# Attention value sums copied from their PSUM bank to SBUF, normalized there a slot later

## The edit

When a block's value sums are complete, VectorE copies bank 4 to a new SBUF tile `avc` (128x512, f32), two slots after the block's last one. The next block's first value matmul waits for this copy and for ScalarE's Ln (which reads bank 5), and no longer for the multiply. ScalarE's Exp(-ln) moves to the slot after the Ln, behind that slot's exponential of scores; the multiply reads `avc` and moves from three to four slots after the block's last one. The output projection of the last pair starts two slots later each. To make room for `avc`, the value weights have one buffer instead of two, with each load waiting for the last projection by the one before, and the first half of the output projection's weights comes in two pieces.

```diff
@@ queue @@
-            out = [(("O", 0, ec), 6) for ec in range(8)]
-            out += [(("O", 1, ec), 14) for ec in range(8)]
+            out = [(("O", 0, ec), 8) for ec in range(8)]
+            out += [(("O", 1, ec), 16) for ec in range(8)]
             out += [(("M", 0), 24), (("S", 0), 24)]
-            out += [(("O", 2, ec), 26) for ec in range(6)]
+            out += [(("O", 2, ec), 28) for ec in range(6)]
...
-            weights = [0] * 6 + weights[6:]
+            weights = [0] * 8 + weights[8:]
@@ buffers @@
-    wvs = [sb("wvs%d" % i, [128, 2048], BF16, O_MISC + 4096 * i) for i in range(2)]
-    wos = [sb("wos0", [128, 4096], BF16, O_MISC), sb("wos1", [128, 4096], BF16, O_W + 16384)]
+    wvs = sb("wvs", [128, 2048], BF16, O_MISC)
+    avc = sb("avc", [128, 512], F32, O_MISC + 4096)
+    wos = [sb("wos0", [128, 2048], BF16, O_MISC), sb("wos1", [128, 2048], BF16, O_MISC + 8192),
+           sb("wos2", [128, 4096], BF16, O_W + 16384)]
@@ tensor, value matmuls @@
                         if (p, b) != (0, 0):
-                            pe.wait_ge(g.avt.sem, g.avt.at(s, *((p, b - 1) if b else (p - 1, 3))))
+                            last = (p, b - 1) if b else (p - 1, 3)
+                            pe.wait_ge(g.avc.sem, g.avc.at(s, *last))
+                            pe.wait_ge(g.rlog.sem, g.rlog.at(s, *last))
@@ scalar @@
             act.activation(rcp[:], bank(5), AF.Ln).then_inc(g.rlog.sem, g.rlog.tick(s, p, b))
+
+        def inverse(s, p, b):
             act.wait_ge(g.rlog.sem, g.rlog.at(s, p, b))
             act.activation(rcp[:], rcp[:], AF.Exp, scale=-1.0).then_inc(g.rcp.sem, g.rcp.tick(s, p, b))
...
                 if n - 2 in ends_in:
                     reciprocal(s, *ends_in[n - 2])
+                if n - 3 in ends_in:
+                    inverse(s, *ends_in[n - 3])
@@ vector @@
+        def taken(s, p, b):
+            dve.wait_ge(g.value.sem, g.value.at(s, p * NSTEP + OFF[b] + 4 * b + 3))
+            if (p, b) != (0, 0):
+                dve.wait_ge(g.avt.sem, g.avt.at(s, *((p, b - 1) if b else (p - 1, 3))))
+            dve.tensor_copy(avc[:], bank(4)).then_inc(g.avc.sem, g.avc.tick(s, p, b))
+
         def normalized(s, p, b):
+            dve.wait_ge(g.avc.sem, g.avc.at(s, p, b))
             dve.wait_ge(g.rcp.sem, g.rcp.at(s, p, b))
-            dve.tensor_tensor(avt[:, p, b * 512:(b + 1) * 512], bank(4), rcp[:], ALU.mult
+            dve.tensor_tensor(avt[:, p, b * 512:(b + 1) * 512], avc[:], rcp[:], ALU.mult
                               ).then_inc(g.avt.sem, g.avt.tick(s, p, b))
...
+                if n - 2 in ends_in:
+                    taken(s, *ends_in[n - 2])
                 for v in sums_in[n]:
...
-                if n - 3 in ends_in:
-                    normalized(s, *ends_in[n - 3])
+                if n - 4 in ends_in:
+                    normalized(s, *ends_in[n - 4])
@@ gpsimd, weight loads @@
-                gp.dma_start(wvs[p].ap().rearrange("p (c n) -> p c n", c=8), wv_r[:, :, p * 256:(p + 1) * 256]
-                             ).then_inc(wvl[p].sem, wvl[p].land(s, p))
+                if p == 0:
+                    gp.dma_start(wvs.ap().rearrange("p (c n) -> p c n", c=8), wv_r[:, :, 0:256]
+                                 ).then_inc(g.wv.sem, g.wv.land(s, 0))
...
-                if p in (0, 2):
-                    k = p // 2 + 2
-                    gp.wait_ge(g.unit.sem, g.unit.at(s, ("V", k - 2, 7)))
...
+                if p in (0, 2, 4):
+                    k = p // 2 + 1
+                    gp.wait_ge(g.unit.sem, g.unit.at(s, ("V", k - 1, 7)))
...
-            gp.wait_ge(g.unit.sem, g.unit.at(s, ("Q", 7, 3)))
-            gp.dma_start(wos[1].ap().rearrange("p (c n) -> p c n", c=8), woT_r[:, :, 512:1024]
+            gp.wait_ge(g.unit.sem, g.unit.at(s, ("SQ", 7)))
+            gp.dma_start(wos[1].ap().rearrange("p (c n) -> p c n", c=8), woT_r[:, :, 256:512]
                          ).then_inc(wol[1].sem, wol[1].land(s))
+            gp.dma_start(wos[2].ap().rearrange("p (c n) -> p c n", c=8), woT_r[:, :, 512:1024]
+                         ).then_inc(wol[2].sem, wol[2].land(s))
```

More of the change, by code:

```diff
@@ L42 @@
 SIGNALS = ("cst", "one", "mk", "up", "comb", "rail", "xl0", "xl1", "xl2", "xl3", "xs", "lnst",
-           "wqk0", "wqk1", "wv0", "wv1", "wo0", "wo1",
+           "wqk0", "wqk1", "wv", "wo0", "wo1", "wo2",
            "unit", "evd", "eva", "sqd", "selm", "bsq", "bias", "cast", "square", "mean", "var", "lgv", "rstd",
-           "nsub", "ln", "score", "expo", "mask", "dsum", "value", "dmm", "rlog", "rcp", "avt",
+           "nsub", "ln", "score", "expo", "mask", "dsum", "value", "dmm", "avc", "rlog", "rcp", "avt",
            "pld0", "pld1", "psum", "pa0", "pa1", "ps", "wl0", "wl1", "wl2", "prod", "zmm", "gelu", "tsum", "add",
@@ L263, in emit_program @@
     g = type("Signals", (), sig)
-    xl, pld, pa, wqk, wvl, wol, wl = ([sig[n + str(i)] for i in range(k)]
-                             for n, k in (("xl", 4), ("pld", 2), ("pa", 2), ("wqk", 2), ("wv", 2), ("wo", 2), ("wl", 3)))
+    xl, pld, pa, wqk, wol, wl = ([sig[n + str(i)] for i in range(k)]
+                        for n, k in (("xl", 4), ("pld", 2), ("pa", 2), ("wqk", 2), ("wo", 3), ("wl", 3)))
     plans = [Plan(0), Plan(1)]
@@ L351, in piece @@
                 if j == 0:
-                    pe.wait_ge(wvl[k % 2].sem, wvl[k % 2].at(s, k))
+                    pe.wait_ge(g.wv.sem, g.wv.at(s, k))
                     if k == 0 and s:
@@ L356, in piece @@
                 ins = pe.matmul(out[:, (j // 8) * 256:(j // 8) * 256 + 256], ln[:, c, t * 128:(t + 1) * 128],
-                                wvs[k % 2][:, c * 256:(c + 1) * 256], start=(c == 0), stop=(c == 7))
+                                wvs[:, c * 256:(c + 1) * 256], start=(c == 0), stop=(c == 7))
             elif kind in ("SK", "SQ"):
@@ L371, in piece @@
                     if sp == 0:
-                        pe.wait_ge(wol[ec // 4].sem, wol[ec // 4].at(s))
-                ins = pe.matmul(out, wos[ec // 4][:, j * 512 + (ec % 4) * 128:j * 512 + (ec % 4) * 128 + 128],
+                        pe.wait_ge(wol[min(ec // 2, 2)].sem, wol[min(ec // 2, 2)].at(s))
+                w = (wos[ec // 2][:, j * 256 + (ec % 2) * 128:j * 256 + (ec % 2) * 128 + 128] if ec < 4 else
+                     wos[2][:, j * 512 + (ec % 4) * 128:j * 512 + (ec % 4) * 128 + 128])
+                ins = pe.matmul(out, w,
                                 avt[:, j, sp * 512:(sp + 1) * 512], start=(j == 0), stop=(j == 7))
@@ L677, in scalar @@
                     reciprocal(s, 7, 3)
+                    inverse(s, 7, 3)
                 for chore in plans[s].chores_act[n]:
@@ L978, in gpsimd @@
                     wqk[i].reached[s, p + 2] = wqk[i].count
-                if p in (0, 2):
-                    k = p // 2 + 2
-                    gp.wait_ge(g.unit.sem, g.unit.at(s, ("V", k - 2, 7)))
-                    gp.dma_start(wvs[k % 2].ap().rearrange("p (c n) -> p c n", c=8), wv_r[:, :, k * 256:(k + 1) * 256]
-                                 ).then_inc(wvl[k % 2].sem, wvl[k % 2].land(s, k))
+                if p in (0, 2, 4):
+                    k = p // 2 + 1
+                    gp.wait_ge(g.unit.sem, g.unit.at(s, ("V", k - 1, 7)))
+                    gp.dma_start(wvs.ap().rearrange("p (c n) -> p c n", c=8), wv_r[:, :, k * 256:(k + 1) * 256]
+                                 ).then_inc(g.wv.sem, g.wv.land(s, k))
                 if s == 0:
@@ L992, in gpsimd @@
             gp.wait_ge(g.unit.sem, g.unit.at(s, ("V", 3, 7)))
-            gp.dma_start(wos[0].ap().rearrange("p (c n) -> p c n", c=8), woT_r[:, :, 0:512]
+            gp.dma_start(wos[0].ap().rearrange("p (c n) -> p c n", c=8), woT_r[:, :, 0:256]
                          ).then_inc(wol[0].sem, wol[0].land(s))
-            gp.wait_ge(g.unit.sem, g.unit.at(s, ("Q", 7, 3)))
-            gp.dma_start(wos[1].ap().rearrange("p (c n) -> p c n", c=8), woT_r[:, :, 512:1024]
+            gp.wait_ge(g.unit.sem, g.unit.at(s, ("SQ", 7)))
+            gp.dma_start(wos[1].ap().rearrange("p (c n) -> p c n", c=8), woT_r[:, :, 256:512]
                          ).then_inc(wol[1].sem, wol[1].land(s))
+            gp.dma_start(wos[2].ap().rearrange("p (c n) -> p c n", c=8), woT_r[:, :, 512:1024]
+                         ).then_inc(wol[2].sem, wol[2].land(s))
             if s == 0:
```

## What the kernel has to compute

```python
x = x + attn(layernorm(x))      # x: 16 x 2048 x 1024, f32; 16 heads of 64, causal
x = x + ffn(layernorm(x))

# attn
q, k, v = x @ w_q, x @ w_k, x @ w_v
probs = softmax(mask(q @ k.T / sqrt(64)))
out = (probs @ v) @ w_o

# ffn: 64 rails of 16 features, 4 heads
y = einsum('btri,hrij->bthrj', xr, rail_maker)
z = einsum('bthrj,hrkj->bthrk', y, rail_up_proj)
out = gelu(z) @ w_cproj.T
```

## Where the time went without the edit

| | before |
|---|---|
| median time of 3 runs | 3044.37 us (3044.01 to 3048.63) |
| profiled execution: time, span of the slowest core | 3045.05 us, 3043.4 us |
| TensorE matmul busy | 2740.8 us (90%) |
| VectorE busy | 1686.0 us (55%) |
| ScalarE busy | 1292.2 us (42%) |
| chain that ended last | PE 79%, issue 7%, DVE 7%, ACT 5%, DMA 2% |
| attention of the second sequence, 1640 to 2150 us | PE 455.01, DVE 247.52, ACT 360.27 of 510 us busy |

### Its profile

The page is one execution under the profiler, slowest core; times in us unless marked ns, Lnnn a source line. Parts: engine busy times, 40 slices in busy tenths (PEclk is TensorE's granted clock), DMA queues, the critical chain, the costliest instruction groups (busy, mean ns, idle before and its releaser), DMA issues.

```text
span 3043.4 us, 45351 instructions; the slowest of 8 cores (3033.7 to 3043.4 us)
## 1 busy us (share of the span) xinstructions
PE 2740.8 (90%) x14492; PEld 1123.3 (37%) x14752; DVE 1686.0 (55%) x2777; ACT 1292.2 (42%) x1236; POOL 208.0 (7%) x306
## 2 busy tenths in 40 slices
PE   4688888887799999999998999989789999999999
PEld 2332233232344444444443333323234444444444
DVE  4655566447766675756444445444665555454544
ACT  3266666765332323232303777776532232323230
POOL 0010100000111111110020000000000000000001
PEclk8899899989999999999998999999899999999999
DMA  7343543502699999995463110050134444444446
GB/s 158 63 101 67 132 98 84 147 7 77 193 262 274 262 266 270 276 270 185 163 214 42 14 16 8 8 139 1 56 107 141 141 139 152 139 139 140 151 152 208
DMA packets 133968, 415.48 MB, mean 137 GB/s; under 512 B 42096, under 2 KB 58736, under 8 KB 104944
## 3 DMA queue, kind: packets, MB, share of 16 engines
q1 hardware_dynamic: 54928, 277.02, 27.6%
q0 software_dynamic: 78816, 135.55, 20.0%
HBM read 376.09 MB, written 88.08 MB: 153 GB/s over the span
## 4 chain that ended last, share of the span: by engine, by line
PE 79%; issue 7%; DVE 7%; ACT 5%; DMA 2%; DVEq 0%; ACTq 0%; SPq 0%; POOL 0%; POOLq 0%
PE PS L546 51%; PE PS L347 5%; PE PS L501 5%; PE PS L477 5%; PE PS L356 4%; ACT EX L660 3%; PE PS L373 3%; PE PS L424 3%; DVE ln L738 2%; PE PS L515 1%; DMA x<-xt 1%; PE PS L507 1%; PE PS L383 1%; PE PS L380 1%; DVE EX L868 1%
## 5 line engine op out<-in xcount | busy, mean ns | idle before, releaser
L546 PE MATMUL PS<-slot,W 128*128 128x512 bf16 x7004 | 1586.4, 381 | 42.7 <-DVE slot L837 25.7
L546 PEld LDWEIGHTS PS<-slot,W 128*128 128x128 bf16 x7168 | 682.8, 98 | 883.1 <-issue 102.3
L910 DVE TENSOR_TENSOR x<-x,PS 128x512 f32<-128x512 f32 x896 | 611.2, 685 | 687.9 <-PE PS L546 687.4
L634 ACT ACTIVATE slot<-PS 128x2048 bf16<-128x2048 f32 x256 | 480.6, 1877 | 1086.6 <-PE PS L424 1086.5
L660 ACT ACTIVATE EX<-PS,bias 128x1024 bf16<-128x1024 f32 (+3 forms) x640 | 623.1, 983 | 324.7 <-PE PS L477 316.5
L837 DVE TENSOR_TENSOR slot<-slot,slot 128x2048 bf16<-128x2048 bf16 x256 | 311.0, 1218 | 0.4
L501 PE MATMUL PS<-EX,vst 128*64 128x512 bf16 (+3 forms) x1280 | 226.2, 371 | 94.0 <-DVE EX L868 56.1
L477 PE MATMUL PS<-qT,kT 64*128 64x512 bf16 (+3 forms) x1280 | 235.5, 364 | 17.2 <-DVE vst L763 7.6
L875 DVE TENSOR_TENSOR DS<-EX,EX 128x1024 bf16<-128x1024 bf16 x192 | 132.4, 690 | 155.2 <-ACT EX L660 131.3
L347 PE MATMUL PS<-ln,wks 128*128 128x512 bf16 x473 | 150.3, 415 | 47.7 <-DVE ln L738 29.9
L501 PEld LDWEIGHTS PS<-EX,vst 128*64 128x64 bf16 x1280 | 76.4, 108 | 282.0 <-issue 278.4
(11 more groups left out here) (87 smaller groups left out, 1370.2 us busy)
## 6 DMA issues: line engine op xcount, KB each, us to landing
W<-wS SPq DMA_DIRECT2D x224, 1024.0 KB, 6.1
x<-xt SPq DMA_DIRECT2D x12, 2048.0 KB, 26.5
pwf<-wcp POOLq DMA_DIRECT2D x48, 512.0 KB, 9.1
wS<-pwf POOLq DMA_DIRECT2D x48, 512.0 KB, 11.6
wS<-pzf POOLq DMA_DIRECT2D x48, 512.0 KB, 8.2
y<-x POOLq DMA_DIRECT2D x64, 256.0 KB, 4.4
xs<-xt SPq DMA_DIRECT2D x4, 2048.0 KB, 11.0
pwa<-wcp POOLq DMA_DIRECT2D x16, 512.0 KB, 8.3
```

The lines of the kernel that those rows point to most:

```text
L546: ins = pe.matmul(bank(e), W[k % 3][:, e * 1024 + j * 128:e * 1024 + j * 128 + 128], op[:, j * 512:(j + 1) * 512], start=(j == 0 and ph in ...
L634: act.activation(slot[where[u][blk]][:, (r % 2) * 2048:(r % 2) * 2048 + 2048], PS[:, 2048:4096], AF.Gelu).then_inc(g.gelu.sem, g.gelu.tick ...
L910: dve.tensor_tensor(to, to, bank(e), ALU.add).then_inc(g.add.sem, g.add.tick(s, u, idx))
```

## Measured

Faster: a run takes 1.6% less time than it did.

| | before | after |
|---|---|---|
| median time | 3045.41 us (3044.01 to 3048.63, 4 runs) | 2997.18 us (2996.78 to 2998.81, 4 runs) |
| ratio after/before | | 0.9841, 95% interval 0.9827 to 0.9856 |
| span of the profiled slowest core | 3043.4 us | 2996.9 us |
| DVE busy | 1686.0 us | 1724.7 us |
| attention, first to last scores, mean of 8 cores, first / second sequence | 567.7 / 503.2 us | 538.3 / 483.4 us |

The account below looks back on a forecast made before the run. The prediction took TensorE as the limit in attention. A gross gain of about 25 us, less 9 us of costs, gave 16 us off: 3028 us, range 3014 to 3043.

Parts of the forecast that it names:

- the value matmuls wait for the multiply and the copy releases them: Attention, new query block: first value matmul waits for the previous block's multiply (0.69 us) behind Ln and Exp (0.59, 0.63 us).
- this wait is 13.3 us in 11 of 64 cases: Attention, block starts: the trace shows 13.3 us of waiting on the multiply in 11 of 64 cases, all of which goes.
- splitting Ln and Exp brings the next exponential forward: ScalarE in attention: split over two slots, Ln and Exp delay the same slot's scores' exponential by 0.59 us instead of 1.22.
- half of the 23.8 us of waits on exponentials: Value matmuls in attention: they wait 23.8 us on exponentials, 29 times; half, 12 us, was counted as gain.
- nothing is gained of the 56.1 us of waits on masks: Value matmuls in attention: 56.1 us of waits on masks behind exponentials, mostly diagonal tiles away from block ends; no gain counted.
- the later output projection, and the multiply of the last block behind the layer norm: After attention: projection two slots later, last multiply after more layer norm work; about 2 us a sample, 4 in all.
- late value weights could turn the result: Rival, single-buffered value weights: loads late by say 10 us at six reloads, about 3088 us; slower was given 0.12.
- 64 copies of the bank cost 5 us on VectorE: VectorE in attention: copies add 44 us, mostly into idle time, but filler banks are emptied later; charged 5 us.

## Afterwards

### Why the direction was right and the size wrong

The change made the kernel 48 us faster (3045.41 to 2997.18 us, ratio 0.9841), where 16 us and at most 30 were forecast.

**Main cause.** Before, the first value matmul of a query block (a core has 62 that follow another in their sequence) waited for the multiply by the reciprocal, which emptied the PSUM bank of the block before. It started 0.25 to 0.36 us after that multiply in 51 of 62 blocks, and TensorE's gaps there summed to 51.3 us on the slowest core (to 54.0 on others); after the change they sum to 1.1 us. Attention became 49.2 us shorter on the mean of 8 cores: 52 us of gaps at block starts went, some 8 us of gaps came up at other places, and about 5 us of TensorE's busy time went with a higher granted clock in the first sequence's attention (0.946 to 0.963), whose cause is open.

The change has two parts that matter here: the copy out of the bank, and the split, which puts the second of ScalarE's two steps for the reciprocal (Ln, then Exp) behind the next exponential of scores. Neither gets the whole gain alone: with the copy alone the kernel took 3026 us, with the split of Ln and Exp alone 3086, with neither 3046, with both 2997. Two chains ended close together at each block start: Ln, Exp and the multiply, which freed the bank, and Ln, Exp and the next exponential, which the value matmuls of the block's third key tile (128 keys) read; those of its first three key tiles run in one go. The copy takes TensorE off the first, the split shortens the second; with the copy alone a gap of some 25 us came up ahead of the third key tile, and the split brought it down to 2.5.

**Step by step.**

- That the value matmuls wait for the multiply and the copy releases them: right, and shown by the gap.
- That this wait is 13.3 us in 11 of 64 cases, the figure beside the multiply in the profile's list of what ended TensorE's idle time ahead of the value matmuls: wrong, and this is the step that failed. It was 51.3 us in 49 blocks on that core. That list puts a wait down to what ended last. At 29 starts an exponential, and at 9 a mask, ended between the multiply and the matmul (an exponential 0.04 us and the multiply 0.25 us before it in one start) and got the blame for 23.8 and 14.2 us. The clue was there: the first value matmul of a block reads neither that exponential nor that mask, and the start 0.25 to 0.36 us after the multiply came back in all 49 of these blocks.
- That splitting Ln and Exp brings the next exponential forward, and that half of the 23.8 us of waits on exponentials goes by it, 12 us added to the other: the half had no row behind it and its size was wrong, since all of it was the same wait under another name (1.4 us is left). Adding was wrong too. The split is worth 29 us with the copy there (3026 to 2997) and costs 40 without it (3046 to 3086), since with the multiply one slot later it then lengthens the chain that frees the bank. That the split brings an exponential forward is right; it is the next slot's, as in the source Ln and Exp stand behind the exponential of their own slot.
- That nothing is gained of the 56.1 us of waits on masks, as they are mostly away from block ends: partly wrong. 14.2 us of them were block starts and went. The same list still says 51.9 us after, because about 10 us came up at other places, 5.9 of them ahead of the fourth key tile of a block.
- That the later output projection, and the multiply of the last block behind the layer norm, cost 4 us: the right size, but not by the first of the two. From the last scores to the feed-forward part it took 37.5 us against 35.6 in each sequence on core 0. With the moved projection and the single value weights alone it stayed at 35.6, and so did the time (ratio 1.0006).
- That late value weights could turn the result: they did not; that same run, which has the single buffer, is level with the kernel before.
- That 64 copies of the bank cost 5 us on VectorE: not settled. The copies were not priced alone. Doubling the multiplies, equal in length, cost 17 us, so such work on VectorE is not free in this kernel.

With the copy alone the gaps ahead of a block's first and third key tile fell by some 30 us together, but attention by only 18.6 us (means of 8 cores). All gaps of TensorE in attention fell by 26.9 us, and its busy time rose by 8.3 us; the value matmuls split into two stretches at some 45 block starts make about 8 us, by an estimate from one such start (0.62 + 0.41 us against 0.84).

The Trainium skill, Perfetto Trace Analysis, section Optimization Strategy, says that one and the same gap coming back on the engine that should be saturated can mean that there is not enough SBUF or PSUM for the next tile. The trace agrees: 49 gaps of that kind, which one more 128x512 f32 tile in SBUF closed (1.0 to 1.3 us left there with the copy alone). The same section advises finding, for each gap, the semaphores waited on and the instruction that updates them. Done from the source, this names the multiply at each of the 62 block starts.

### What to carry to other kernels

Where a matmul waits for several things, do not size the wait by the name that the profile gives it: take the program's own dependencies, and look for the producer whose end precedes the start by the same short time in every case (here 0.25 to 0.36 us). Sum the gaps at the place itself before forecasting: here 51.3 us where the row said 13.3. And when one wait is taken away, ask what ends just behind it: here the copy alone got 19 of 48 us until the next chain was shortened too.

### What was not expected of the hardware

The multiply took 691 ns with both f32 operands in SBUF and 692 ns with one of them in PSUM, and the f32 copy out of PSUM 690 ns, so for this 128x512 tile the place of the operand made no difference to VectorE. And 64 more multiplies of that kind, 44 us of work, cost 17 us, though VectorE was busy only 58% of the span without them.
